# A graph kernel: one of 13 gathered tiles loaded row by row by SyncE in every sixth step, and a reordered last step

## The diff under test

In steps 9, 15, ..., 87 (14 of the 94) POOL skips the last of the 13 tiles. SyncE loads the 128 source numbers of that tile into one partition, reads them into registers eight at a time, and issues one DMA of one table row for each, in four parts of 32 rows spread over its loop; TensorE waits for them before that half step. The application of the normalization of chunks 10 to 12 goes from VectorE to ScalarE. The results of the first three chunks are made in other steps (with a count that sends other inputs to the general path), most products with the bases come after the second half's sums, and in the last step the transposes, roots and additions stand in another order.

```diff
@@ -80,10 +80,10 @@
 OUT_ORDER = list(range(3, 11)) + [0, 1, 2, 11, 12]
-OUT_AT = [-(-(OUT_TILES * (c + 1) + LATEST - REGION) // STEP_TILES) - 1 for c in range(3, 11)] + [GROUPS - 1, GROUPS, GROUPS, STEPS - 2, STEPS - 1]
+SORTED_DONE = [(GROUPS - 5, OUT_BLOCKS * P), (GROUPS - 2, 2 * OUT_BLOCKS * P)]
+OUT_AT = [-(-(OUT_TILES * (c + 1) + LATEST - REGION) // STEP_TILES) - 1 for c in range(3, 11)] + [step for step, end in SORTED_DONE] + [GROUPS - 1, STEPS - 2, STEPS - 1]
 LAGGED, QUICK = range(0, 8), range(8, 12)
 FINAL = STEPS - 1
-LAST_QUICK = [m for m in QUICK if OUT_AT[m] + 2 >= FINAL]
 UNIT_BANKS = [0, 1, 6]
@@ -113,8 +113,17 @@
 
+SP_STEPS = list(range(9, STEPS - 4, 6))
+SP_PARTS = [(0, 32), (32, 64), (64, 96), (96, P)]
+SP_TILE = STEP_TILES - 1
+
+
+def by_sp(step, j):
+    return j == SP_TILE and step in SP_STEPS
+
+
 def rows_until(half):
-    return sum(PARTS_OF_STEP[n % 2][1] - PARTS_OF_STEP[n % 2][0] for n in range(half % 5, half + 1, 5))
+    return sum(not by_sp(n // 2, j) for n in range(half % 5, half + 1, 5) for j in range(*PARTS_OF_STEP[n % 2]))
 
@@ -264,6 +273,8 @@
         LOCN = cut(12928, PER * P)[0:GROUPS, :].rearrange("p (c e) -> p c e", c=PER)
+        GS = cut(19840, D)
+        ROW_OF = [cut(19968 + j * P, P).bitcast(I32) for j in range(2)]
         reprT = XT
...
@@ -508,12 +522,44 @@
                 sp.dma_start(rows(x1_d, at, nb), in_blocks(made_in(c), nb)).then_inc(s_x1, 16)
+            def numbers_loaded(k):
+
+                first = (REGION + SP_STEPS[k] * STEP_TILES + SP_TILE) * P
+                sp.dma_start(ROW_OF[k % 2][0:1, :], bass.AP(src.tensor, first, [[P, 1], [1, P]])).then_inc(s_rowof[k % 2], 16)
+
+            def rows_loaded(k, part):
+
+                if k == 0 and part == 0:
+                    for j in range(2):
+                        sp.wait_ge(s_x1p[j], 16 * (KEPT_CHUNK // 2))
+                    sp.wait_ge(s_x1, 16 * (len(CHUNKS) - KEPT_CHUNK))
+                    sp.wait_ge(s_low, len(CHUNKS))
+                    numbers_loaded(0)
+                if part == 0:
+                    sp.wait_ge(s_rowof[k % 2], 16 * (k // 2 + 1))
+                    if k:
+                        sp.wait_ge(s_u, UNIT[SP_STEPS[k - 1], "tile", 1] + 1)
+                    if k + 1 < len(SP_STEPS):
+                        numbers_loaded(k + 1)
+                first, end = SP_PARTS[part]
+                for at in range(first, end, 8):
+                    numbers = nc.values_load_multi_w_load_instructions(
+                        ROW_OF[k % 2][0:1, at:min(at + 8, end)], engines=(mybir.EngineType.SP,), min_val=0, max_val=N - 1,
+                        skip_runtime_bounds_check_because="every source is a node's number")[1]
+                    for i, node in enumerate(numbers):
+                        sp.dma_start(GS[at + i:at + i + 1, :], x1_d[bass.ds(node, 1), :]).then_inc(s_sprow[k % 2], 16)
+
             kept = 0
...
                     kept += 1
+                if s + 1 in SP_STEPS:
+                    rows_loaded(SP_STEPS.index(s + 1), 0)
                 types_spread(s)
+                for part in (1, 2, 3):
+                    if s + 2 - part in SP_STEPS:
+                        rows_loaded(SP_STEPS.index(s + 2 - part), part)
             for m in range(kept, len(OUT_ORDER)):
@@ -624,6 +670,8 @@
                 n, i = 2 * step + j // UNIT_TILES, j % UNIT_TILES
+                if by_sp(step, j):
+                    continue
                 if i == 0 and n >= 5:
@@ -754,6 +802,16 @@
 
+            def applied(c):
+
+                at, nb, b = CHUNKS[c]
+                h = c % 2
+                act.wait_ge(s_shift, c - KEPT_CHUNK + 1)
+                for j in range(nb):
+                    made = made_in(c)[:, j * P:(j + 1) * P]
+                    last = nc.scalar.activation(made, made, ACT.Identity, scale=st[:, h, 4, j:j + 1], bias=st[:, h, 5, j:j + 1])
+                last.then_inc(s_ln, 1)
+
             def halved(c):
@@ -770,9 +828,13 @@
                         deviation(c - 1)
+                    if c - 1 >= KEPT_CHUNK:
+                        applied(c - 1)
                     if c - 2 in PASS_CHUNKS[p] and c - 2 < KEPT_CHUNK:
...
                 deviation(PASS_CHUNKS[p][-1])
+                if p == 3:
+                    applied(PASS_CHUNKS[p][-1])
                 for c in PASS_CHUNKS[p][-2:]:
@@ -834,10 +896,7 @@
                     if s == FINAL and i == 0:
-                        for m in LAST_QUICK:
-                            if OUT_AT[m] + 1 >= FINAL:
-                                rectified(m)
-                            rooted(m)
+                        rectified(QUICK[-1])
                 if s + 1 in GROUP_AT:
@@ -846,12 +905,13 @@
                 for m in QUICK:
-                    if s - 2 == OUT_AT[m] and m not in LAST_QUICK:
+                    if s - 2 == OUT_AT[m] and m != QUICK[-1]:
                         rooted(m)
...
 
+            rooted(QUICK[-1])
             rectified(len(OUT_ORDER) - 1)
@@ -1107,8 +1167,11 @@
                     first, end = PARTS_OF_STEP[i]
+                    if by_sp(s, end - 1):
+                        k = SP_STEPS.index(s)
+                        pe.wait_ge(s_sprow[k % 2], 16 * P * (k // 2 + 1))
                     for j in range(end - first):
-                        last = nc.tensor.matmul(bank(UNIT_BANKS[n % 3], BASIS, j * BASIS), G[:, half % 5 * UNIT_TILES + j, :],
+                        last = nc.tensor.matmul(bank(UNIT_BANKS[n % 3], BASIS, j * BASIS), GS if by_sp(s, first + j) else G[:, half % 5 * UNIT_TILES + j, :],
                                                 C[s % 2][:, first + j, :, :].rearrange("p b j -> p (b j)"), start=True, stop=True)
@@ -1168,9 +1231,9 @@
                 for u in units_in(s):
-                    if u[1:] == ("tile", 1):
+                    if u[1:] == ("tile", 1) and s < FINAL:
                         for m in QUICK:
-                            if min(OUT_AT[m] + 2, FINAL) == s:
+                            if OUT_AT[m] + 2 == s:
                                 result_transposed(m)
@@ -1182,11 +1245,14 @@
                             sources(GROUP_AT[s + 1])
-                        if s:
-                            times_bases(s - 1)
+                    if s and u[1:] == ("tile", 1 if s in GROUP_AT else 0):
+                        times_bases(s - 1)
                 for m in LAGGED:
...
                         result_transposed(m)
+            for m in QUICK:
+                if OUT_AT[m] + 2 >= FINAL:
+                    result_transposed(m)
             last_bases(False)
...
@@ -1418,6 +1489,9 @@
                 link(nc.vector.reciprocal(st[:, h, 4, 0:nb], st[:, h, 3, 0:nb]))
+                if by_act:
+                    nc.vector.scalar_tensor_tensor(st[:, h, 5, 0:nb], mv[:, h, 0:nb, 0], -1.0, st[:, h, 4, 0:nb], ALU.mult, ALU.mult).then_inc(s_shift, 1)
+                    return
                 for j in range(nb):
@@ -1435,7 +1509,9 @@
                 dve.sem_inc(s_y, 1)
-                stats(h, nb, c + 1, made_in(c))
+                if c >= KEPT_CHUNK + 2:
+                    dve.wait_ge(s_ln, c - 1)
+                stats(h, nb, c + 1, made_in(c), by_act=c >= KEPT_CHUNK)
 
@@ -1536,24 +1612,27 @@
 
-            def additions(s):
-                heads = [(table[0:1, REGION + s * STEP_TILES:REGION + (s + 1) * STEP_TILES], HEAD_MAX, SPAN, 0)]
+            def additions(s, early=False, late=False):
+                begin, end = UNIT_TILES * late, UNIT_TILES if early else STEP_TILES
+                heads = [(table[0:1, REGION + s * STEP_TILES + begin:REGION + s * STEP_TILES + end], HEAD_MAX, SPAN, 0)]
                 if s in GROUP_AT:
...
                 n = added(s - 1) if s else 0
+                if late:
+                    n += UNIT_TILES
                 for values, most, span, first in heads:
...
                         skip_runtime_bounds_check_because="the table is clamped where it is made")[1]
-                    if first == 0:
+                    if late:
+                        dve.wait_ge(s_w, s + 2)
+                    elif first == 0:
                         dve.wait_ge(s_w, s + 1)
...
                         to, at = 4 + s % 2, first + i * span
-                        if s == FINAL and at >= EARLY:
-                            if at == EARLY:
-                                dve.wait_ge(s_w, s + 2)
-                            to, at = 4 + (s - 1) % 2, at - EARLY
+                        if late:
+                            to = 4 + (s - 1) % 2
                         a = reprT[:, bass.ds(base, span)]
@@ -1609,6 +1688,8 @@
                     additions(s - 1)
+                if s == FINAL:
+                    additions(FINAL, early=True)
                 for m in LAGGED:
@@ -1618,7 +1699,7 @@
             residual(len(OUT_ORDER) - 1)
-            additions(FINAL)
+            additions(FINAL, late=True)
             summed(len(OUT_ORDER) - 1)
```

(10 more changed lines are left out.)

## The program it belongs to

```python
# x [6250,128], src/dst [200000] (sorted by dst), 32 edge types
def _L0_gnn_ref(x, edge_index, edge_weight, W1, b1, W2, b2):
    h = _sage_layer(x, src, dst, edge_weight, W1, b1)   # weighted mean over edges, concat, linear, relu
    h = _sage_layer(h, src, dst, edge_weight, W2, b2)
    return h / max(norm(h), eps)
def _L1_gnn_ref(h, src, dst, etype, norm, weight, w_comp, bias_param):
    hsrc = h[src]
    coef = w_comp[etype]
    msg = 0
    for b in range(8):
        msg = msg + hsrc @ weight[b] * coef[:, b][:, None]
    msg = msg * norm
    node_repr = segment_sum(msg, dst, num_segments=6250)
    return relu(node_repr + bias_param)
x = layernorm(x + L0(x, [src, dst], edge_weight, ...))
x = layernorm(x + L1(x, src, dst, edge_type_32, edge_weight1, ...))
```

## The kernel as it stood

| what | value |
|---|---|
| median of three runs | 3627.17 us (3623.57 to 3632.64) |
| the profiled execution's own time | 3625.51 us |
| its span in the trace | 3623.8 us |
| TensorE busy | 3389.1 us (94%) |
| VectorE busy | 2441.0 us (67%) |
| POOL busy | 2296.8 us (63%) |
| ScalarE busy | 1279.4 us (35%) |
| first gather, last gather issued | 2039.7 us, 3577.6 us |
| granted TensorE clock from 2050 to 3500 us | 0.96 to 0.98 of full speed |
| DMA share from 2050 to 3500 us | 0.25 to 0.26 |

### Its profile

How to read it: one execution, slowest core, us unless ns; L and a number is a source line. 1 busy time by engine, 2 the same in 40 slices (tenths; PEclk the granted TensorE clock), 3 DMA queues, 4 the chain that set the end, 5 groups by cost and what they waited for, 6 DMA issues and landing times.

```text
span 3623.8 us, 51346 instructions
## 1 busy us (share of the span) xinstructions
PE 3389.1 (94%) x17449; PEld 2335.5 (64%) x17449; DVE 2441.0 (67%) x4216; ACT 1279.4 (35%) x3165; POOL 2296.8 (63%) x2636
## 2 busy tenths in 40 slices
PE   3999999998999999999999699999999999999995
PEld 2899999996554444544444377676767676777764
DVE  7999999997777776102202576777776767777764
ACT  5999999996000000000100122222222222222221
POOL 5888888885003445444441377777777777777773
PEclk6999999999999999999999799999999999999996
DMA  6677777777878999999999222222222222222221
GB/s 184 191 206 205 207 206 209 206 206 242 290 259 269 271 276 291 276 291 292 284 294 297 81 67 67 68 67 69 67 70 65 70 65 70 68 67 68 67 67 40
DMA packets 489720, 602.75 MB, mean 166 GB/s; under 512 B 47872, under 2 KB 415780, under 8 KB 489364
## 3 DMA queue, kind: packets, MB, share of 16 engines
q1 hardware_dynamic: 435871, 508.03, 46.9%
q0 software_dynamic: 53584, 91.37, 9.8%
HBM read 430.82 MB, written 168.42 MB: 165 GB/s over the span
## 4 chain that ended last, share of the span: by engine, by line
PE 54%; ACT 19%; POOL 10%; DVE 6%; issue 5%; DMA 5%; DVEq 0%; POOLq 0%; SPq 0%; ACTq 0%
PE PS L1029 25%; ACT arena L677 12%; POOL arena L629 10%; PE PS L1096 9%; PE PS L1133 6%; ACT arena L693 6%; PE PS L1111 4%; DMA arena<-adjacency 4%; PE PS L1124 3%; PE PS L1076 2%; PE PS L916 2%; DVE XT L1560 1%; DMA arena<-x_table,rec 1%; PE PS L1086 1%; PE PS L1118 1%
## 5 line engine op out<-in xcount | busy, mean ns | idle before, releaser
L629 POOL DMA_INDIRECT arena<-x_table,rec x1222 | 1166.7, 955 | 468.1 <-issue 358.1
L916 PE MATMUL PS<-arena 128*98 128x128 f32 x6272 | 761.6, 279 | 46.2 <-DVE arena L1299 13.9
L614 POOL DMA_INDIRECT sorted_records<-arena x346 | 385.4, 1114 | 638.9 <-PE PS L1029 607.9
L916 PEld LDWEIGHTS PS<-arena 128*98 128x98 f32 x6272 | 708.4, 166 | 95.9 <-issue 50.6
L573 POOL TENSOR_SCALAR arena<-iota,H,arena 128x98 f32<-128x98 f32 x980 | 674.1, 701 | 91.1 <-PE PS L916 88.6
L677 ACT ACTIVATE arena<-arena 128x98 f32<-128x98 f32 x1568 | 583.0, 687 | 13.6 <-DVE arena L1297 13.5
L1029 PE MATMUL PS<-arena,X 128*128 128x512 f32 (+1 forms) x1274 | 532.1, 573 | 21.2 <-DMA arena<-adjacency 21.1
L1029 PE MATMUL PS<-arena,H 128*128 128x512 f32 (+1 forms) x1274 | 526.6, 570 | 6.2 <-DMA arena<-adjacency 6.0
L693 ACT ACTIVATE arena<-PS 98x1024 f32<-98x1024 f32 x392 | 519.8, 1326 | 11.5 <-PE PS L916 11.3
L1560 DVE TENSOR_TENSOR XT<-XT,PS 128x8 f32 (+1 forms) x1586 | 272.1, 172 | 328.0 <-PE PS L1133 102.5
L1299 DVE TENSOR_TENSOR arena<-PS,H 128x2048 f32<-128x2048 f32 x196 | 446.9, 2280 | 0.0
(11 more groups left out here) (232 smaller groups left out, 2941.1 us busy)
## 6 DMA issues: line engine op xcount, KB each, us to landing
arena<-adjacency SPq DMA_DIRECT2D x294, 768.0 KB, 6.7
adjacency<-arena SPq DMA_DIRECT2D x196, 784.0 KB
arena<-adjacency SPq DMA_DIRECT2D x98, 832.0 KB, 6.1
arena<-x_table,rec POOLq DMA_INDIRECT x1222
arena<-in_edge_type SPq DMA_DIRECT2D x279, 48.0 KB
arena<-in_edge_type SPq DMA_DIRECT2D x93, 64.0 KB
sorted_records<-arena POOLq DMA_INDIRECT x346, 6.5
out<-H SPq DMA_DIRECT2D x12, 256.0 KB, 2.4
```

Source lines behind the costliest of these rows:

```text
L614: pool.indirect_dma_start(rec2_d, bass.IndirectOffsetOnAxis(ap=SLOT[:, t:t + 1], axis=0), R4[:, t, :], None).then_inc(s_scat, 16)
L629: pool.indirect_dma_start(G[:, n % 5 * UNIT_TILES + i, :], None, x1_d, bass.IndirectOffsetOnAxis(ap=SRC[:, t:t + 1], axis=0)).then_inc(s_g ...
L916: last = nc.tensor.matmul(bank(2 * q + j // 4, P, j % 4 * P)[0:M1, :], S1[:, r, :], S2[:, r, :], start=True, stop=True)
```

## Expected

The prediction took POOL's gathers to bound the kernel from about 2040 us on, also after the change; savings of 17.6, 2 and 15.5 us summed to 35 us, from 3627 to 3592 us, range 3580 to 3612.

## On the chip

New time over old: 1.006, so slower.

The changed kernel takes 3651.43 us (median of 10 runs, 3643.41 to 3656.49) against 3628.41 us before; the ratio is 1.006 (95% interval 1.0049 to 1.007). It is 0.6% slower, where 1% faster was forecast. The profiled execution took 3654.79 us, with a span of 3653.0 us.

What follows compares the result with a forecast made beforehand.

Steps and rivals of the forecast that it cites:

- POOL remains the bound: Stage behind the dense layers: with 14 gathers fewer POOL averages 16.2 us a step, TensorE needs 15.4 us.
- three other parts: Forecast savings: 17.6 us of POOL gathers, 2 us of normalization before the gathers, 15.5 us in the last step.
- The first term: In 14 of the 94 steps SP takes over one tile: 14 x 1.26 = 17.6 us less of POOL.
- SyncE's cost: SyncE's 128 row loads per six steps: 0.5 us a row with register loads, 64 us in all, within 97 us.
- The way to slower that was named: SyncE at 1 us a row misses 97 us, TensorE waits some 30 us in 14 rounds: about 4010 us; slower 0.12.
- The second and third terms: Before the gathers, VectorE drops three chunks' normalization, 2 us; last step, chunks finished and additions taken earlier, 15.5 us.

## Afterwards

### Why the prediction was wrong

**The main cause.** The change moves the products with the bases of each step behind the second half's sums, 1.7 us later, and this one line costs about 49 us: with it put back alone the kernel took 3590.88 us, 0.75% faster than before, and with it the change is 0.6% slower. VectorE adds these products. Eight times VectorE works on a result chunk right behind the additions, and then TensorE waited 2.06 us for the chunk's sum and, one step on, 4.24 us for a small copy by ScalarE that stood in the queue behind a root, which waited for VectorE's late statistics. With the root moved behind that copy, and nothing else, the changed kernel ran in 3601.78 us, 0.5% faster than before. Both waits exist with the old order too, at 0.29 and 2.46 us; 3.5 us more of waiting and the lower clock behind it lengthen the steps around a chunk from about 7 to 13 us over the undisturbed 15.4, and eight times 6 us is most of the loss. Steps 88 and 89 of the 94 (counted from 0), behind the last of these chunks, add to it: 47.8 us in the trace, against 39.9 us with the products put back.

**"POOL remains the bound": the step that failed.** It was argued that TensorE needs 15.4 us a step and POOL, with 14 gathers fewer, 16.2 us on average. The 15.4 us hold for steps without a result chunk only. TensorE's own path has the chunks' stalls in it: already before, one step in ten took 20 to 21 us, hidden behind POOL, whose gathers ran on meanwhile. Over ten steps POOL needs 162 us; TensorE with the old order 15.4 x 10 plus about 7, with the new order 15.4 x 10 plus 13 (0.9, 3.8 and 8.4 us in the three steps near 2500 us), which is 167 us and the new bound. The traces agree: ten steps took 164.3 us before, when POOL set the pace, 167.2 us after, and 160.8 us with the products put back. Even then POOL was no longer the slower one: TensorE waited 1.1 us for gathers from 2100 to 3450 us, where it had waited 17.0 us before. So the step fails for SyncE's rows alone, by a hair, and with the moved products by 5 us in ten steps. With SyncE's rows taken away the changed kernel took 3640.43 us, 1.0059 of before and as slow as with them: the gathers saved counted for nothing.

**The moved products were left out of the sum.** The diff showed them; the forecast priced three other parts and passed over the one move that applies to 90 steps. Moved in the kernel before and nowhere else, they cost 0.38%.

**The first term, 17.6 us for 14 gathers: right in size, but only with the products in their old place.** With the products put back, SyncE's rows are worth 0.44%, 16 us (0.9925 with them, 0.9969 without; the intervals leave some 7 us either way). Without them POOL sets the pace, with them TensorE does. With the products late they are worth nothing.

**SyncE's cost, 0.5 us a row: right.** 32 rows took 16.1 us; an issue 0.228 us, a load of eight registers 0.78 us. The Trainium skill, DMA: Bandwidth & Descriptors, section SWDGE vs HWDGE vs iDMA, says that hardware makes SyncE's descriptors with a faster set-up than the software on POOL; this trace agrees for one issue, 0.228 us against 0.94 us for a gather, though that gather brings 128 rows. The way to slower that was named, a SyncE that does not keep up, did not occur in the changed kernel, and the real one was not among those considered.

**The second and third terms, 2 us for ScalarE's part of the normalization and 15.5 us for the last step: too large together.** With products and gathers as before, the rest of the change is worth 0.31%, 11 us. The start is as forecast: it took 2.8 us less, from VectorE's first operation behind the last dense products to the clearing of the sums 27.4 us before (2010.89 to 2038.25) and 24.6 us after (2015.52 to 2040.13). The end was mis-sized: with the products back, the last gather is issued 37.5 us before the end of the span, against 46.3 us before, a gain of 9 us. What was left out is what the chunks finished earlier cost where they now stand. From the start of step 90 to the end the kernel with the products put back takes 79.2 us, against 94.0 before, 14.8 us less and nearly the 15.5 of the forecast; but steps 88 and 89 ahead of it take 39.9 us instead of 30.4. TensorE waits there for ScalarE's small copy, as around the other chunks; before, it waited for none in these two steps. The longest such wait, in its timeline (L1133 of the changed kernel is the product that needs the copy):

```profile
3491.09 0.61 PE L1133 MATMUL PS<-wcd,arena 128*128 128x32 f32 x2 [4.43 <-ACT arena L849]
```

The last additions begin 22 us behind the last gather, because one result chunk of four blocks and the additions of the step before still stand ahead of them on VectorE.

**The clock about doubles a small wait.** Stretches of the kernel after around one chunk (us from the start, length, busy us and instructions of each engine, granted clock, DMA share, GB/s):

```profile
2484.00:2501.00 17.00, 15.38 (x90) 11.51 (x88) 12.50 (x31) 4.09 (x9) 13.04 (x14) 1.00 0.30 80
2502.00:2512.00 10.00, 10.00 (x48) 6.05 (x46) 7.61 (x10) 1.09 (x2) 7.56 (x9) 0.83 0.28 74
2524.00:2532.00 8.00, 8.00 (x27) 3.19 (x27) 7.80 (x10) 0.00 (x0) 5.95 (x7) 0.63 0.33 84
2534.00:2545.00 11.00, 11.00 (x61) 8.10 (x60) 5.21 (x25) 3.08 (x8) 8.26 (x10) 1.00 0.27 73
```

TensorE's granted clock is 1.00 from 2484 to 2501 us; after the wait of 2.06 us it is 0.83 from 2502 to 2512 us, and after that of 4.24 us 0.63 from 2524 to 2532 us, then 1.00 again. At the lower level (1.2 instead of 2.4 GHz) for a part of them, the 21 products of the sorted group take 6.22 and 7.27 us instead of 4.54 us (chain of waits):

```profile
2501.82 6.22 PE PS L1156 x21
2524.55 7.27 PE PS L1156 x21
```

So 6.3 us of waiting made 12 us of longer steps; the rest of the 13 us, 0.9 us, lies in the step ahead of the first wait. The Trainium skill, TensorE: Matmul & The Clock Gate, section HAM oscillation, describes a matmul kernel whose TensorE is throttled again by each wait for data, so that the next products start at the lower clock; the granted clocks of 0.83 and 0.63 behind the two waits here are of that kind.

### What to carry to other kernels

Before a gain on the bounding engine is summed, work out the next engine's path with its rare long steps in it: the slack that counts is that of ten steps together, not that of the plain one. Work finished earlier is not gone from the sum either: the chunks taken out of the end gave 14.8 us there and cost 9.5 us in the two steps that now hold them. Follow every move of an instruction through the in-order queues behind it: the cost of a product 1.7 us later showed two engines further on, in a small copy that stood behind an instruction with a late input. Such a copy belongs ahead of anything that waits on a lagging engine; here that order alone was worth 1.1%.

### What the runs showed of the hardware

One register load of eight numbers on SyncE takes 0.68 to 1.14 us (median 0.78), and a DMA of one 512-byte row from a register address is issued in 0.228 us, with a register move of 0.03 us between two. 1792 such loads beside POOL's gathers left the gathers' own cost alone: 955 ns the mean with and without them. In the chunk shown, the granted clock fell behind a wait of 2.06 us: 1.00 ahead of it, 0.83 over the 10 us behind it.
